# Two transformer layers on one core: order of score, transposed-score and value matmuls in attention

### What is the reference?

```python
scores = jnp.einsum('bhsl,bhtl->bhst', q, k) * scale
scores = jnp.where(mask, scores, -jnp.inf)        # position s sees t <= s
w = jax.nn.softmax(scores, axis=-1)
oh = jnp.einsum('bhst,bhtd->bhsd', w, v)
```

### What does the change do?

Within a step pair TensorE now issues three transposed scores, each with one score matmul behind it as long as there are any, then the turn if the pair has one, then the first value step, the fourth transposed score, a fourth score matmul, the second value step, and what score matmuls are left. Before, all four transposed scores, all score matmuls and the turn came ahead of both value steps, and in pair 2, the first with score matmuls of the next item, these came behind the four. The ring order of the banks follows: a turn stands behind the third score matmul of its pair. On ScalarE the copies of turned rows (`rows`) come before the last exponential of the pair instead of after it, and both stores of value results one step later.

```diff
+EARLY = 3
@@ ring_order
-            order += pair_units(n, h, last)
+            units = pair_units(n, h, last)
+            order += units[:EARLY]
             order += [(n, "turn1")] if h == TURN_OWN else []
             order += [(n + 1, "turn0")] if h == TURN_NEXT and n < last else []
+            order += units[EARLY:]
@@ tensor
+            def value_step(i, p, prev, s):
+                if s >= 0:
+                    pv(i, p, s)
+                elif prev is not None:
+                    pv(*prev, NSTEP + s)
+
             def item(i, p, prev, nxt):
                 ...
-                    for s in (2 * h, 2 * h + 1):
-                        for a in range(HP):
-                            score2(i, p, s, a)
-                            if ahead and AHEAD[h - 1]:
-                                score1(*ahead.pop(0))
                     if nxt is not None and AHEAD[h] and not AHEAD[h - 1]:
                         pe.wait_ge(s_st[nxt[1]], nxt[0] * (16 * DMAS) + 16 * DMAS)
-                    for m, u in ahead:
-                        score1(m, u)
+                    for j in range(EARLY):
+                        score2(i, p, 2 * h + j // HP, j % HP)
+                        if j < len(ahead):
+                            score1(*ahead[j])
                     if h == TURN_OWN:
                         turn(n, 1)
                     if nxt is not None and h == TURN_NEXT:
                         turn(n + 1, 0)
-                    for s in (2 * h - LAG, 2 * h + 1 - LAG):
-                        if s >= 0:
-                            pv(i, p, s)
-                        elif prev is not None:
-                            pv(*prev, NSTEP + s)
+                    value_step(i, p, prev, 2 * h - LAG)
+                    score2(i, p, 2 * h + 1, 1)
+                    for j in range(EARLY, min(EARLY + 1, len(ahead))):
+                        score1(*ahead[j])
+                    value_step(i, p, prev, 2 * h + 1 - LAG)
+                    for j in range(EARLY + 1, len(ahead)):
+                        score1(*ahead[j])
@@ scalar
                         nc.scalar.activation(pt[s % PTS][:, a, at:QC], PS2[u % 3][:, at:QC],
                                              ACT.Exp).then_inc(s_exp, 1)
-                    if s == 1 and prev is not None:
+                        if a == 0 and s == 2 * TURN_OWN + 1:
+                            rows(i, p, 1)
+                        if a == 0 and nxt is not None and s == 2 * TURN_NEXT + 1:
+                            rows(*nxt, 0)
+                    if s == 2 and prev is not None:
                         store(*prev, 1)
-                    if s == 2 * TURN_OWN + 1:
-                        rows(i, p, 1)
-                    if s == 3 + LAG:
+                    if s == 4 + LAG:
                         store(i, p, 0)
-                    if nxt is not None and s == 2 * TURN_NEXT + 1:
-                        rows(*nxt, 0)
```

### Where does the old version spend its time?

The page is one execution under the profiler, slowest core; times in us unless marked ns, Lnnn a source line. Parts: engine busy times, 40 slices in busy tenths (PEclk is TensorE's granted clock), DMA queues, the critical chain, the costliest instruction groups (busy, mean ns, idle before and its releaser), DMA issues. The chain is left out here.

```text
span 2204.9 us, 26090 instructions
## 1 busy us (share of the span) xinstructions
PE 1902.4 (86%) x8744; PEld 1327.4 (60%) x8744; DVE 1281.4 (58%) x2716; ACT 796.9 (36%) x1517; POOL 471.5 (21%) x622
## 2 busy tenths in 40 slices
PE   6978999999665999659969999996748999999996
PEld 4554454444555877438845554553627888888885
DVE  5565677776575455363345777775775444444443
ACT  2144556556152555230015565553033112212110
POOL 0002234431312333100013333331301111111111
PEclk9987999999886999879979999998978999999998
DMA  7103343343442566730023443443030000000002
GB/s 282 46 16 80 77 101 91 79 99 82 167 191 105 193 210 209 300 134 1 0 57 77 95 98 77 108 103 139 38 133 1 29 29 29 1 29 29 29 1 77
DMA packets 64220, 200.74 MB, mean 91 GB/s; under 512 B 13408, under 2 KB 13920, under 8 KB 59744
## 3 DMA queue, kind: packets, MB, share of 16 engines
q1 hardware_dynamic: 57856, 178.73, 26.9%
q0 software_dynamic: 6240, 20.45, 2.8%
HBM read 100.83 MB, written 31.20 MB: 60 GB/s over the span
## 5 line engine op out<-in xcount | busy, mean ns | idle before, releaser
L1021 ACT ACTIVATE at_pt<-bank 128x512 f32<-128x512 f32 (+3 forms) x768 | 324.0, 496 | 238.4 <-PE bank L943 237.7
L1061 DVE CUSTOM_DVE_ANT_0 bank<-bank,neg_row 128x128 f32<-128x128 f32 (+3 forms) x512 | 242.0, 513 | 156.8 <-PE bank L908 156.5
L908 PE MATMUL bank<-at_ks,at_qs 96*128 96x512 f32 (+3 forms) x768 | 266.0, 389 | 53.3 <-DMA at_ks<-at_kh 32.1
L943 PE MATMUL bank<-at_qs,at_ks 128*128 128x512 f32 (+3 forms) x768 | 268.9, 390 | 28.3 <-ACT at_pt L1021 25.7
L933 PE MATMUL bank<-at_pt,at_ve 128*64 128x512 f32 (+3 forms) x1536 | 292.9, 503 | 0.0
L943 PEld LDWEIGHTS bank<-at_qs,at_ks 128*128 128x128 f32 x768 | 140.6, 193 | 172.8 <-issue 73.9
L834 POOL TENSOR_SCALAR_AFFINE_SELECT at_pt<-at_pt 128x256 f32<-128x256 f32 x256 | 104.1, 406 | 518.4 <-ACT at_pt L1021 516.9
L908 PEld LDWEIGHTS bank<-at_ks,at_qs 96*128 96x128 f32 x768 | 148.7, 199 | 104.0 <-issue 32.7
L1802 PE MATMUL bank<-h_l1b_hi,ffn_whi 128*128 128x512 f32 x512 | 200.7, 392 | 9.8 <-DVE h_l1b_lo L1930 9.8
L1802 PE MATMUL bank<-h_l1b_lo,ffn_whi 128*128 128x512 f32 x512 | 200.6, 392 | 0.0
L1802 PE MATMUL bank<-h_l1b_hi,ffn_wlo 128*128 128x512 f32 x512 | 200.3, 391 | 0.0
(11 more groups left out here) (317 smaller groups left out, 3459.7 us busy)
## 6 DMA issues: line engine op xcount, KB each, us to landing
moe_wo<-in_L_ffn_wo SPq DMA_DIRECT2D x39, 512.0 KB, 4.2
at_qs<-at_qh SPq DMA_DIRECT2D x128, 128.0 KB, 2.4
at_ks<-at_kh SPq DMA_DIRECT2D x128, 128.0 KB, 2.4
wmod<-in_L_wmod SPq DMA_DIRECT2D x12, 1024.0 KB, 11.3
at_ks<-at_kl SPq DMA_DIRECT2D x64, 128.0 KB, 2.4
at_qs<-at_ql SPq DMA_DIRECT2D x64, 128.0 KB, 2.4
k_l<-at_res SPq DMA_DIRECT2D x64, 128.0 KB, 2.4
moe_wi<-in_L_ffn_wi SPq DMA_DIRECT2D x8, 1024.0 KB, 8.9
```

What stands on the lines that cost most here:

```text
L908: nc.tensor.matmul(bank(n, u)[:, 0:cols], qs[n % 2][0:3 * HD, a, q * P:(q + 1) * P], ks[n % 2][0:3 * HD, a, c * QC:c * QC + cols], start=T ...
L943: nc.tensor.matmul(PS2[u % 3][:, at:QC], ks[p][:, a, tb * P:(tb + 1) * P], qs[p][:, a, c * QC + at:(c + 1) * QC], start=True, stop=True).t ...
L1021: nc.scalar.activation(pt[s % PTS][:, a, at:QC], PS2[u % 3][:, at:QC], ACT.Exp).then_inc(s_exp, 1)
L1061: nc.vector.tensor_tensor_reduce(out=here, in0=here, in1=t.neg_row[:, QC - n:QC], scale=-1.0, scalar=3e38, op0=ALU.add, op1=ALU.min, accum ...
```

### How long did it take before?

| | before |
|---|---|
| time, median of 3 runs | 2207.19 us (2203.89 to 2214.31) |
| the profiled execution's own time | 2206.57 us |
| its span | 2204.9 us |
| TensorE busy | 1902.4 us, 86% |
| VectorE busy | 1281.4 us, 58% |
| ScalarE busy | 796.9 us, 36% |
| GpSimd busy | 471.5 us, 21% |
| transposed scores (L943), 768 | 268.9 us busy, 28.3 us idle before them |
| scores (L908), 768 | 266.0 us busy, 53.3 us idle before them, 32.1 of it for a DMA |
| value matmuls (L933), 1536 instructions | 292.9 us busy, 0.0 us idle before them |

### Faster or slower?

Run time went up by 2.5%.

| | before | after |
|---|---|---|
| time, median | 2207.99 us (4 runs) | 2264.27 us (4 runs, 2259.67 to 2273.71) |
| ratio | | 1.0252, 95% interval 1.0227 to 1.0277 |
| span of the profiled execution | 2204.9 us | 2272.0 us |
| TensorE idle before transposed scores | 28.3 us, 25.7 of it for the exponential | 51.3 us, 48.4 of it "issue" |
| item period where nothing disturbs it | 22.96 us | 24.09 us |

The change made the kernel slower by 56 us, 2.5%. The item period is the distance in the trace between the turn of one item and the same turn of the next. Over 28 such periods, 14 in each attention block, the trace of before adds up to 655.3 us and that of after to 723.8 us: the whole difference of the two spans lies in attention.

A forecast was written before the change was run, and what follows sets the result against it. TensorE was taken to bound the attention blocks. Stalls removed less changes of kind, 1.1 - 0.66 = 0.44 us per item over 32 items, 14 us, plus some 3 us, made 17 us: 2190 us, between 2165 and 2213.

The forecast's parts named there:

- 1.1 us per item of stalls removed: Pairs 1 and 2: TensorE stalls at transposed scores and bunched score matmuls, 0.48 + 0.45 + 0.17 us, should mostly go.
- 0.66 us for more changes of matmul kind: Each attention item: six more changes from value to score matmuls on TensorE, 0.11 us each, as the price.
- some 3 us for a smoother feeding of VectorE: Attention blocks: a further gain of some 3 us in all, taking the forecast gain from 14 to 17 us.
- The strongest way to the other side: In attention items: change of kind 0.2 us, half of 1.1 us goes; 21 us lost, 2228 us; slower had 0.13.
- The 0.87 us that the prediction put ahead of the fourth transposed score: Within a step pair: a value step of 0.87 or 1.73/2 us ahead of this score helps remove its stall.
- 0.44 us and 14 us: Attention: net gain of 1.1 - 0.66 us per item, times 32 items, before the VectorE term.
- the 0.11: Score after a value step holds TensorE 0.34 us against 0.23 for the next: price of one change, in us.

The follow-up runs named there:

- the kernel with the wait hidden: Changed order with all transfers; in pair 2 three transposed scores precede the wait, in pair 5 the fourth precedes the first value step; 2188.03 us, ratio 0.9914.

### Why was the prediction wrong?

The prediction said 2190 us, 17 us faster, as the net of 1.1 us per item of stalls removed against 0.66 us for more changes of matmul kind, and some 3 us for a smoother feeding of VectorE. The kernel took 2264.27 us, 1.0252 times the time before (1.0227 to 1.0277).

**The main cause.** The diff moved the wait for the operand transfers from behind the four transposed scores of pair 2 to ahead of them, and it set the last transposed score of an item, which starts those transfers, behind a value step. The transfers need 9.30 us from the first issue to the last landing (310.87 to 320.17), and up to 10.79 us in some items. Before, pair 2 came 8.98 us after the first issue, and its transposed scores, 1.6 us with their own wait, covered the remainder. After, it came 7.96 us after it and could not begin: TensorE stood idle for 1.42 us per item where nothing else disturbed it, 48.4 us over the profiled run, and went on within 0.1 us of the last landing in each of 28 items. With four of the twelve transfers left out the changed order took 2187.51 us. With all transfers, and only the order of pair 2's first matmuls and of one transposed score in pair 5 put back, it took 2188.03 us. These are 77 and 76 us below the changed kernel, and 0.991 times the time before (0.989 to 0.993).

**The step of the prediction that failed** is the list of what the change moves: it named the transposed scores, the score matmuls, the turn and the row copies, and left the one line with `pe.wait_ge(s_st...)` out, though the diff shows it above the first transposed score. The trace of before had what was needed to price it: twelve issues of 0.6 us, a landing time of 2.4 us, and pair 2 starting 8.98 us after the first issue, before a value step of 0.86 us (half of 1.72 us for two) was set ahead of that issue. The strongest way to the other side, as predicted, was a dearer change of matmul kind (0.2 us) with VectorE holding up turn and banks, 2228 us. Both parts of it happened: the change cost 0.35 us, and the turn of pair 1 waited 0.27 us for VectorE. But they did not make the loss, since without the wait for the transfers the new order was faster than the old.

**The clock.** Over 28 item periods the profiled execution took 83.9 us more than that of the kernel with the wait hidden (723.8 against 639.9). Idle time ahead of scores and transposed scores is 44 us of this (48.4 against 4.2); the other 40 us or so are half clock, in which TensorE spent 92 us. That execution was the slowest of four, so in the median, where the whole loss against the hidden wait is 76 us, the clock's part is nearer to 30, an estimate from these numbers. After an idle time of 1.78 us, for one, the granted clock went from 1.00 to 0.50 for about 10 us; its mean from 200 to 500 us was 0.94. With the wait hidden it was 1.00 there, with the same work. The Trainium skill (TensorE: Matmul & The Clock Gate, "What's actually happening") has the same two states, 2.4 and 1.2 GHz, and has them follow TensorE's activity; the trace agrees, at 1.00 and 0.50. That idle time brings the fall is shown by its going with the wait in two different edits; in the 13 items of 28 where it fell, TensorE had waited 1.61 to 2.91 us for transfers that took longer than usual, and in the rest 1.36 to 1.54 us. One wait of 1.82 us brought no fall, and why is open. A clock loss was in no term of the sum.

**The stalls.** That the fourth transposed score would no longer wait for an exponential was right as far as it goes: that wait went from 25.7 us of idle time to next to nothing. (The 0.87 us that the prediction put ahead of the fourth transposed score is one value step in pair 1; in pair 2 it is the time of both, and one is half of it. The wait was gone there too.) But pair 1, where the wait was longest, gained nothing by it. The way from its first transposed score to that of pair 2 took 3.41 us before and 3.53 us in the new order with four transfers left out: the dearer change of kind and the 0.27 us that the turn now waits for VectorE took its place.

**The net gain** was about right in size, once the wait is out of the way: with four transfers left out of either order the new one gained 22.95 - 22.64 = 0.31 us per item and 10 us in all (2197.48 to 2187.51), where 0.44 us and 14 us had been said for it. That is luck, for it lay elsewhere than was said: pair 2 gave 0.67 us (3.69 to 3.02) and pair 5 0.34, and the other four lost 0.70 together. And both terms were too small. A way from score to value matmuls and back cost 0.35 us (4.41 against 4.06 us for one and the same pair), not 0.11, so 2.1 us per item instead of 0.66; the 0.11 was read from the first score after a value step alone and left out the way back. So the gain works out at 2.1 + 0.3 = 2.4 us per item, not 1.1. That the rest of it comes from the spreading of the score matmuls, of which VectorE had released some late, is likely but not shown. With the spreading kept and the value steps put together, the kernel took 2162.75 us, 0.9794 times the time before (0.9777 to 0.9812), and 25 us less than with them apart. The late fourth transposed score, the idea of the change, was a net loss. How the 2.4 us divide among single waits was not measured.

### What carries over to other kernels?

When a diff reorders work, list the waits that it moves as well as the instructions, and set beside each the landing time of what it waits for; a wait that costs nothing in one place can idle the engine four matmuls earlier, and what starts a transfer belongs to the same sum. The Trainium skill (DMA: Bandwidth & Descriptors, "Rules for kernel authors") advises to issue a transfer early and wait for it late; here putting back both, the wait and the start, was worth 76 us. Interleave matmuls to spare another engine, but price each change of kind as out and back, and prefer spreading that needs no such change.

### What did the runs show of the hardware?

Idle times of 1.6 to 2.9 us on TensorE can cost more than themselves: in the profiled execution 48 us of idle time came with some 40 us more in half clock. Leaving out a third of the transfers in the old order, whose steady period did not move (22.96 and 22.95 us), took away its four periods of about 25.4 us and two of 23.95, and the kernel became 12 us faster. In one of the four the granted clock fell to 0.50 after TensorE had waited 0.29 and then 1.19 us, at 285 and 287 us; what made VectorE release the bank late there was not tried.

Going from fp32r score matmuls to float32 value matmuls of 64 columns and back costs 0.35 us in all (4.41 against 4.06 us for one and the same group of matmuls), without any wait on another engine. The profile names no releaser for it.
